# Slots of half a block, and more blocks held between their two uses, in a graph layer with a residual norm

**Profiler page.** The page is one execution under the profiler, slowest core; times in us unless marked ns, Lnnn a source line. Parts: engine busy times, 40 slices in busy tenths (PEclk is TensorE's granted clock), DMA queues, the critical chain, the costliest instruction groups (busy, mean ns, idle before and its releaser), DMA issues.

```text
span 973.9 us, 8512 instructions
## 1 busy us (share of the span) xinstructions
PE 834.2 (86%) x2720; PEld 500.0 (51%) x2720; DVE 625.8 (64%) x903; ACT 491.2 (50%) x589; POOL 130.6 (13%) x124
## 2 busy tenths in 40 slices
PE   0087797797898989989898999899999988999996
PEld 0032332342343444545565666566766655777774
DVE  0321511522424445777888797978888889899996
ACT  6444043052140523537473646368696645598882
POOL 3000000000000100000000000000011129254333
PEclk9999999999999999999999999999999999999998
DMA  8999999999999999999999999999999998788692
GB/s 360 421 419 421 421 417 421 419 420 421 419 420 420 419 420 420 419 420 420 419 414 365 378 401 357 390 345 422 419 384 419 412 411 346 292 348 334 265 383 110
DMA packets 57211, 378.05 MB, mean 388 GB/s; under 512 B 6480, under 2 KB 6480, under 8 KB 12624
## 3 DMA queue, kind: packets, MB, share of 16 engines
q1 hardware_dynamic: 57168, 377.51, 95.3%
HBM read 373.29 MB, written 4.19 MB: 388 GB/s over the span
## 4 chain that ended last, share of the span: by engine, by line
PE 40%; DMA 32%; DVE 16%; issue 6%; ACT 4%; SPq 1%; POOL 1%; ACTq 0%; DVEq 0%; POOLq 0%
DMA slot<-adj_dram 24%; PE prod L494 11%; DVE slot_r L587 8%; DMA slot<-flat_dram 7%; PE resident L494 7%; PE prod L507 5%; PE prod L511 5%; PE prod L509 5%; ACT slot L791 2%; PE resident L507 2%; DVE part L580 2%; PE resident L511 2%; PE resident L509 2%; ACT hi L784 1%; DVE part L581 1%
## 5 line engine op out<-in xcount | busy, mean ns | idle before, releaser
L494 PE MATMUL prod<-slot,y 128*128 128x512 f32 x704 | 323.8, 602 | 36.0 <-DMA slot<-adj_dram 29.2
L791 ACT ACTIVATE slot<-slot 128x2048 f32<-128x2048 f32 (+3 forms) x124 | 181.4, 1463 | 239.9 <-DMA slot<-flat_dram 239.9
L587 DVE TENSOR_TENSOR slot_r<-slot,hi 128x1024 fp32r<-128x1024 f32 x204 | 251.6, 1258 | 72.0 <-ACT hi L784 71.4
L784 ACT ACTIVATE hi<-slot 128x1024 fp32r<-128x1024 f32 x204 | 210.0, 1053 | 167.6 <-DMA slot<-adj_dram 112.5
L494 PEld LDWEIGHTS prod<-slot,y 128*128 128x128 f32 x704 | 132.6, 192 | 190.7 <-issue 182.0
L595 DVE TENSOR_TENSOR acc<-acc,prod 128x512 f32<-128x512 f32 x163 | 110.4, 681 | 120.7 <-PE prod L494 117.1
L509 PE MATMUL prod<-slot_r,y_hi 128*128 128x512 f32 x416 | 163.9, 394 | 0.0
L507 PE MATMUL prod<-hi,y_hi 128*128 128x512 f32 x306 | 143.0, 467 | 11.5 <-DVE slot_r L587 11.3
L494 PE MATMUL resident<-slot,y 128*128 128x512 f32 x256 | 117.5, 597 | 15.0 <-DMA slot<-adj_dram 15.0
L511 PE MATMUL prod<-hi,y_lo 128*128 128x512 f32 x306 | 119.7, 391 | 0.0
L509 PEld LDWEIGHTS prod<-slot_r,y_hi 128*128 128x128 f32 x416 | 78.3, 188 | 26.9 <-issue 13.4
(11 more groups left out here) (72 smaller groups left out, 648.1 us busy)
## 6 DMA issues: line engine op xcount, KB each, us to landing
slot<-adj_dram SPq DMA_DIRECT2D x256, 1024.0 KB, 14.1
slot<-flat_dram SPq DMA_DIRECT2D x92, 1024.0 KB, 15.7
xin<-x_dram SPq DMA_DIRECT2D x16, 256.0 KB, 10.4
slot<-x_dram SPq DMA_DIRECT2D x16, 256.0 KB, 9.2
out_dram<-slot SPq DMA_DIRECT2D x16, 256.0 KB, 5.3
lam_sb<-lam_dram SPq DMA_DIRECT2D x1, 0.5 KB, 2.8
```

The costliest lines, as they stand in the source:

```text
L494: mm = pe.matmul(bank(x), y[:, p, k * D:(k + 1) * D], slots[b.slot][:, k * W:(k + 1) * W], start=(begins and done == 1), stop=(last and do ...
L587: nc.vector.tensor_tensor(slots_r[b.slot][:, cols], slots[b.slot][:, cols], hi_part(n, F32), ALU.subtract).then_inc(lo_ready, 1)
L784: nc.scalar.activation(hi_part(n), slots[b.slot][:, h * HALF:(h + 1) * HALF], ACT.Copy).then_inc(hi_ready, 1)
L791: ins = nc.scalar.activation(part_of, part_of, ACT.Copy, accum_out=flat_sum[:, b.r, k, j:j + 1])
```

**Old kernel.**

| What | Value |
|---|---|
| Profiled execution, time | 975.75 us |
| its span | 973.9 us |
| Granted TensorE clock, mean | 0.993 |
| PE busy | 834.2 us (86%) |
| DVE busy | 625.8 us (64%) |
| ACT busy | 491.2 us (50%) |
| Queue q1 | 377.51 MB, 95.3% of 16 engines' span |
| Blocks loaded | 256 + 92 flat, 1024 KB each |

**Computes.**

```python
# x: (8192, 128) f32, adj: (8192, 8192) f32, lambda_ = 1.0
lambda_max = 1.0 + relu(lambda_)
alpha = (2.0 * lambda_max - 2.0) / lambda_max
beta = 2.0 / lambda_max
Ak = alpha * I + beta * adj
row_sum = Ak.sum(axis=1)
d_inv_sqrt = power(row_sum, -0.5)
d_inv_sqrt = where(isinf(d_inv_sqrt), 0.0, d_inv_sqrt)
A = d_inv_sqrt[:, None] * Ak * d_inv_sqrt[None, :]
out = layernorm(x + A @ x, axis=-1)
```

**Modification.** The 17 slots of 1 MB become 34 slots of half a block: each block is loaded by two transfers of 512 KB with 4 KB per partition (before: one of 1 MB with 8 KB), each with its own slot, wait and release. The constants of `choose` change, so that up to 12 blocks are held in a step where it was 10, and the four diagonals nearest the main one are held in any case. Slots are chosen by estimated time of release, to which a constant is added for slots that a product frees. Flat blocks are laid out anew on the host, so that a half block needs one or two sums; their sums go to two alternating buffers, and two start-up operations (one memset and ScalarE's wait for the memsets) go. The buffers of the last step are counted in halves.

```diff
-SLOTS = 17
-BAND = 3
-HELD_MAX = 10
+SLOTS = 34
+BAND = 4
+HELD_MAX = 12
...
-EPI_SLOTS = 5
+EPI_SLOTS = 10
...
-WIDE_SLOTS = 2
+WIDE_SLOTS = 4
+AFTER_PRODUCT = 2
...
         def freed(s):
-            return self.release[last[s]] if last[s] else 0
+            if last[s] is None:
+                return 0
+            b, h = last[s]
+            return self.release[b] + h / 2 + (0 if b.flat else AFTER_PRODUCT)
...
-            s = min(free, key=freed)
...
+            for h in range(2):
+                s = min(free, key=freed)
...
+                b.slot[h], b.round[h], b.before[h] = s, rounds[s], last[s]
+                last[s] = (b, h)
...
+def flat_parts(i, n):
+
+    full = n // 2
+    if i < K * full:
+        return [(i // full, i % full, 0, HALF)]
+    i -= K * full
+    return [(2 * i, full, 0, W), (2 * i + 1, full, W, HALF)]
...
             def load(b):
-                if b.after_sum is not None:
-                    sp.wait_ge(summed, b.after_sum)
-                if b.after_flat is not None:
-                    sp.wait_ge(flat_summed, b.after_flat)
-                if b.after_product is not None:
-                    sp.wait_ge(multiplied, b.after_product)
-                sp.dma_start(slots[b.slot][:, :], adj_block(b)).then_inc(slot_loaded[b.slot], 16)
+                for h in range(2):
+                    if b.before[h]:
+                        slot_free(sp, b.before[h])
+                    sp.dma_start(slots[b.slot[h]][:, :], adj_half(b, h)).then_inc(slot_loaded[b.slot[h]], 16)
...
-                wait_load(pe, b)
...
                 for k in plain:
                     done += 1
-                    mm = pe.matmul(bank(x), y[:, p, k * D:(k + 1) * D], slots[b.slot][:, k * W:(k + 1) * W],
+                    if k % 2 == 0:
+                        wait_load(pe, b, k // 2)
+                    mm = pe.matmul(bank(x), y[:, p, k * D:(k + 1) * D], rows_k(b, k),
...
             def flat_sums(b):
-                wait_load(act, b)
-                for k, j, lo, hi_ in flat_parts(b.piece, flat_of[b.r]):
-                    part_of = slots[b.slot][:, lo:hi_]
-                    ins = nc.scalar.activation(part_of, part_of, ACT.Copy, accum_out=flat_sum[:, b.r, k, j:j + 1])
-                ins.then_inc(flat_summed, 1)
+                if b.piece == 0 and b.r >= 2:
+                    act.wait_ge(folded, b.r - 1)
+                for h in range(2):
+                    wait_load(act, b, h)
+                    for k, j, lo, end in flat_parts(2 * b.piece + h, flat_of[b.r]):
+                        part_of = slots[b.slot[h]][:, lo:end]
+                        ins = nc.scalar.activation(part_of, part_of, ACT.Copy,
+                                                   accum_out=flat_sum[:, b.r % 2, k, j:j + 1])
+                    ins.then_inc(flat_summed, 1)
```

More of the change, by code:

```diff
@@ L58, in __init__, with done @@
         self.halves = []
-        self.slot = self.round = None
-        self.after_sum = self.after_flat = self.after_product = None
+        self.slot, self.round, self.before = [None, None], [None, None], [None, None]
+    def done(self, h):
+        return 2 * (self.flat_no if self.flat else self.m) + h + 1
 class Item:
@@ L239, in hi_buf @@
     def hi_buf(self, n):
-        return n % HI_BUFS if n < self.wide_half else (n - self.wide_half) % (HI_BUFS + 2 * WIDE_SLOTS)
+        return n % HI_BUFS if n < self.wide_half else (n - self.wide_half) % (HI_BUFS + WIDE_SLOTS)
     def bank_free(self, x):
@@ L257, in freed, with take @@
         def freed(s):
-            return self.release[last[s]] if last[s] else 0
+            if last[s] is None:
+                return 0
+            b, h = last[s]
+            return self.release[b] + h / 2 + (0 if b.flat else AFTER_PRODUCT)
+        def take(count):
+            slots = sorted(free, key=freed)[:count]
+            free.difference_update(slots)
+            return slots, [last[s] for s in slots]
         for b in self.loads:
             if self.epi is None and b in late and b.sum_no is None:
-                self.epi = sorted(free, key=freed)[:EPI_SLOTS]
-                self.epi_before = [last[s] for s in self.epi]
-                free -= set(self.epi)
+                self.epi, self.epi_before = take(EPI_SLOTS)
             if self.wide is None and b in wide:
-                self.wide = sorted(free, key=freed)[:WIDE_SLOTS]
-                self.wide_before = [last[s] for s in self.wide]
-                free -= set(self.wide)
-            s = min(free, key=freed)
[L270 to L292, removed]
+                self.wide, self.wide_before = take(WIDE_SLOTS)
+            for h in range(2):
+                s = min(free, key=freed)
+                assert last[s] is None or self.release[last[s][0]] < self.at[b]
+                rounds[s] += 1
+                b.slot[h], b.round[h], b.before[h] = s, rounds[s], last[s]
[6 more added lines that the diff above has]
+    return [(2 * i, full, 0, W), (2 * i + 1, full, W, HALF)]
 def gnn_resnorm(nc, x, adj, flat, lam, out):
@@ L301, in gnn_resnorm @@
     flat_from = {r: sum(flat_of[q] for q in range(r)) for r in flat_of}
-    PARTS = max((p[1] + 1 for r, n in flat_of.items() for j in range(n) for p in flat_parts(j, n)), default=1)
+    PARTS = max((n + 1) // 2 for n in flat_of.values())
     held_sums = {st.t + 1: len(st.sums) for st in plan.steps}
@@ L309, in gnn_resnorm @@
     first_resident = NP - RESIDENT
-    adj_rows = adj.rearrange("c r p f -> (c r p) f")
+    adj_rows = adj.rearrange("c r h p f -> (c r h p) f")
     x_rows = x.rearrange("(r p k) d -> (r p) (k d)", p=P, k=K)
@@ L339, in gnn_resnorm @@
         rs = sb("rs", [P, 5, K])
-        flat_sum = sb("flat_sum", [P, NP, K, PARTS])
+        flat_sum = sb("flat_sum", [P, 2, K, PARTS])
         flat_all = sb("flat_all", [P, K])
@@ L353, in gnn_resnorm @@
         with ExitStack() as early:
-            slots = [early.enter_context(nc.sbuf_tensor(f"slot{s}", [P, K * W], F32)) for s in range(SLOTS)]
-        slots_r = [sb(f"slot_r{s}", [P, K * W], F32R) for s in range(SLOTS)]
+            slots = [early.enter_context(nc.sbuf_tensor(f"slot{s}", [P, HALF], F32)) for s in range(SLOTS)]
+        slots_r = [sb(f"slot_r{s}", [P, HALF], F32R) for s in range(SLOTS)]
         prod = ps("prod", [P, BANKS * 512])
@@ L390, in gnn_resnorm, with adj_half, rows_k @@
         stored = sem("stored")
-        def adj_block(b):
+        def adj_half(b, h):
             if b.flat:
-                return flat[flat_from[b.r] + b.piece]
-            return adj_rows[(b.c * NP + b.r) * P:(b.c * NP + b.r + 1) * P, :]
+                return flat[2 * (flat_from[b.r] + b.piece) + h]
+            at = 2 * (b.c * NP + b.r) + h
+            return adj_rows[at * P:(at + 1) * P, :]
+        def rows_k(b, k):
+            return slots[b.slot[k // 2]][:, k % 2 * W:(k % 2 + 1) * W]
         def bank(x):
@@ L403, in hi_part @@
             j = plan.hi_buf(n)
[L404 to L407, removed]
+            part_of = hi[:, j, :] if j < HI_BUFS else slots_r[plan.wide[j - HI_BUFS]][:, :]
+            return part_of if dtype == F32R else part_of.bitcast(F32)
         def panel(r):
@@ L412, in panel, with wait_load, slot_free @@
             j = r - first_resident
-            return slots[plan.epi[K]][:, j * W:(j + 1) * W]
+            return slots[plan.epi[NP // 2 + j // 2]][:, j % 2 * W:(j % 2 + 1) * W]
         def turned(e):
             return row_ps[:, :] if e % 2 else prod[:, (BANKS - 1) * 512:BANKS * 512]
[L418 to L428, removed]
+        def wait_load(eng, b, h):
+            eng.wait_ge(slot_loaded[b.slot[h]], 16 * b.round[h])
+        def slot_free(eng, before):
+            b, h = before
+            eng.wait_ge(flat_summed if b.flat else multiplied, b.done(h))
         def own_x(e):
-            return slots[plan.epi[e // K]][:, e % K * W:(e % K + 1) * W]
+            return slots[plan.epi[e // 2]][:, e % 2 * W:(e % 2 + 1) * W]
         def by_k(ap):
@@ L445, in load @@
             def load(b):
-                if b.after_sum is not None:
-                    sp.wait_ge(summed, b.after_sum)
-                if b.after_flat is not None:
-                    sp.wait_ge(flat_summed, b.after_flat)
-                if b.after_product is not None:
-                    sp.wait_ge(multiplied, b.after_product)
-                sp.dma_start(slots[b.slot][:, :], adj_block(b)).then_inc(slot_loaded[b.slot], 16)
+                for h in range(2):
+                    if b.before[h]:
+                        slot_free(sp, b.before[h])
+                    sp.dma_start(slots[b.slot[h]][:, :], adj_half(b, h)).then_inc(slot_loaded[b.slot[h]], 16)
             def load_own(e, x):
-                slot_free(sp, plan.epi_before[e // K])
+                slot_free(sp, plan.epi_before[e // 2])
                 sp.dma_start(own_x(e), x_rows[x.r * P:(x.r + 1) * P, :]).then_inc(xe_loaded[e], 16)
@@ L508, in product @@
```

(55 more changed lines are left out.)

**Predicted.** Transfers were taken to set the pace to about 500 us, in part to 800 us, then compute alone. 977.3 us plus 11 (shorter rows net of saved loads) minus 4 (second half) gave 984 us, 80% range 970 to 996.

**Outcome.** The kernel now needs 2.9% more time.

The change made the kernel slower: 1005.38 us (median of 4 runs, 1003.99 to 1006.78) against 977.36 us before, a ratio of 1.0288 with a 95% interval of 1.0267 to 1.0309. The forecast was 984 us, with a range up to 996 us.

The account below looks back on a forecast made before the run.

Parts of the forecast that it names:

- The direction: Whole kernel: slower than 977.3 us, at a chance of 0.65, against 0.22 for faster and 0.13 for within 0.3%.
- rows of 4 KB slow them to 407 GB/s: First 500 us: rows shrink from 8 to 4 KB, 2.58 us a block, 16 us more over 200 blocks.
- two loads saved: Before 500 us: two of the five loads saved by the limit of 12 fall here, worth 5 us.
- The price of a row: First 500 us: a straight line between 2 KB and 8 KB rows gives 161 ns for 4 KB, 16 us over 200 blocks.
- not 11: Start of step 8: 11 us later, the cost of shorter rows net of the 5 us saved by two loads.
- The step that failed: Second half: 4 us back, from two loads saved and earlier releases by halves, against two blocks less of free space.
- The 14 to 16 us: Up to about 500 us: a load lands 14 to 16 us after issue, so five or six blocks stand queued.
- The load saved in the final step: Final step: the last of the five loads saved by the limit of 12 falls here, worth nothing.

**Why the prediction was wrong.**

The scale of each of the 16 rows of blocks comes from one power operation on GpSimd; "rows 7 to 11" is the time from that operation of row 7 to that of row 11, four steps of sixteen. The main cause of the slowdown is the space that the two more held blocks take from the loads in flight between rows 7 and 11. Raising the limit from 10 to 12 in the kernel before, and nothing else, lengthened that stretch from 197.24 to 224.11 us. In the changed kernel with the limit back at 10, taking the same two blocks of space away (30 half slots in place of 34) lengthened it from 197.88 to 223.96 us, with the held blocks and the loads left as they were. In the changed kernel itself it took 223.26 us.

| Kernel | Rows 0 to 7, us | Rows 7 to 11, us | Row 11 to end, us |
|---|---|---|---|
| Before | 429.80 | 197.24 | 295.63 |
| Changed | 435.41 | 223.26 | 294.57 |
| Changed, 10 held | 440.70 | 197.88 | 295.92 |
| Changed, 10 held, 30 half slots | 440.67 | 223.96 | 295.99 |
| Before, 12 held | 425.07 | 224.11 | 293.56 |
| Before, rows of 4 KB | 440.25 | 205.10 | 295.61 |

- **The direction and the first stretch.** The prediction said that transfers set the pace in the first half, that rows of 4 KB slow them to 407 GB/s, and that two loads saved give back 5 us. The rate was 409 GB/s, and raising the limit alone gained 4.7 us there. The Trainium skill ("DMA: Bandwidth & Descriptors", section "iDMA fabric — 4 AXI ports for 8 engines, asymmetric across TPBs") tells of a lone load stream of 1 MiB transfers in rows of 4 KiB at 408.7 GB/s; this trace agrees with its 409 GB/s, in transfers of 512 KB. But this stretch holds only 5.6 us of a loss of 30.4 us between the profiled spans, so the direction came out right by the smaller part.
- **The price of a row was too high.** The prediction took 0.08 us a block over 200 blocks, 16 us. With rows of 4 KB alone the stretch lost 10.5 us over the 168 loads issued in it, 0.06 us each. Net of the saved loads the changed kernel lost 5.6 us there, not 11.
- **The step that failed.** For the second half the prediction set releases by halves against two blocks less of free space, and took 4 us back. The two were named and never priced, and the shorter rows were counted in the first half alone. Rows 7 to 11 show the prices, one edit after the other: with rows of 4 KB alone the stretch lost 7.9 us (197.24 to 205.10 us); the rest of the change at 10 held (half slots with waits and releases of their own, the new layout and choice of slots) gave 7.2 us back (to 197.88 us); two blocks less of space cost 26.1 us (to 223.96 us); holding five blocks more in that space gave back 0.7 us (to 223.26 us). So the gains that the prediction put at 4 us were 7.9 us, and the space that it let them outweigh cost more than three times that. The sign of this term was wrong, in the very stretch in which the prediction saw that slots come free late.
- **Why the space mattered there and not before.** From row 0 to 7, raising the limit alone cut the time from issue to landing of an adj load from 19.3 to 14.3 us, and the rate stayed at 420 and 419 GB/s: the queue had more than it needed. From row 7 to 11 it was 8.6 us before the change, with the DMA engines at 0.97; the queue was already short. With the limit alone raised it was 5.8 us at 0.88; in the changed kernel it was 6.2 us at 0.91, and ScalarE's waits for these loads went from 45.7 to 88.1 us. The limit on held blocks is the same on both sides of row 7, but only after it was the space short. The 14 to 16 us that the prediction read for the first half are medians over the whole kernel and hide both the 19.3 us and the 8.6 us. That slots come free later after row 7 because compute is fuller there (VectorE was busy for 166.1 of 197.2 us, and for 185.8 of 429.8 us before it) fits these rows, but no run tests it.
- **What the TensorE clock adds.** The granted clock in rows 7 to 11 was 0.94 in the changed kernel (0.99 before), and TensorE was busy for 201.2 us in place of 184.5 us there. The clock is not needed for the loss: with only the limit raised, the step from row 9 to 10 took 56.78 us in place of 48.55 us at a granted clock of 1.00 in both. And in two executions with the same mean clock, 0.988, the changed kernel with 10 held took 988.01 us with 34 half slots and 1012.81 us with 30, 24.8 us apart. That leaves little of the 26 us for the clock; how much it adds in the single steps stays open.
- **The last stretch.** The load saved in the final step was called worth nothing. Row 11 to the end gained 1.1 us in the changed kernel and 2.1 us with 12 held in whole slots.

The sum as measured, by the spans of the profiled executions: 10.5 us for the rows of 4 KB ahead of row 7, less 4.7 us for two loads, plus 26.0 us in the middle, less 1.1 us at the end, is 30.7 us; the spans differ by 30.4 us (973.9 and 1004.3). With rows of 4 KB alone row 0 came 1.9 us later, which is not in this sum, as the changed kernel reached row 0 at 51.06 us (51.23 before); the two start-up operations that it leaves out may make up for it, but no run shows that.

**What to carry to other kernels.**

Buffers that hold data for later use are paid for in loads in flight; before more is held, read the time from issue to landing in each stretch, and where it is short while the DMA engines already idle a little, price the space first. Here five loads saved were worth 5 to 7 us, and the two blocks of space for them cost 26 us. Smaller slots help where slots come free late, but do not replace two blocks of space, and in a stretch where transfers set the pace their shorter rows only cost.

**What the runs showed of the hardware.**

- Loads in rows of 4 KB (transfers of 512 KB) ran at 409 GB/s and in rows of 8 KB (transfers of 1 MB) at 420 GB/s, 2.6% apart, with the DMA engines at a busy share of 1.03 and 1.01. So a busy share of one doesn't say that two kernels move bytes at the same rate.
- The gain of halves depends on whether transfers set the pace. Putting the half slots and what comes with them (separate waits and releases, the new layout and choice of slots) under rows of 4 KB, with 10 blocks held, changed rows 0 to 7 by 0.4 us (440.25 to 440.70) and rows 7 to 11 by 7.2 us (205.10 to 197.88). The Trainium skill ("Perfetto Trace Analysis", section "DMA Optimizations") says that smaller pieces may finish the whole sooner where the DMA engines are generally idle. These engines were not (0.97 busy in rows 7 to 11 before), and no gain over whole transfers came of it here: splitting the transfers alone made the stretch 7.9 us longer, and with slots, waits and releases by halves it was 197.88 us against 197.24 us.
- The same loss of space gave the same stretch, 223.3 to 224.1 us, in three kernels: with whole slots and rows of 8 KB, and with half slots at either limit.
